# A macaron block on one core: its indirect gathers paced by the results of the expert loop

## The diff under test

One function call per batch becomes eight `fetch(f, b, j)` calls, one gather each, with waits or other work between them. In the first FFN, gather j of batch 0 waits for result 9 + j (`r_ev`). Batch 1 is fetched behind the loop (after the last down product), its gathers alternating with single `halved` or `weights` calls; batches 2 and 3 alternate with `weights` calls. In the second FFN batch 0 waits for result 9 + j; batch 1 for results 17 to 20, two gathers each; batch 2 for results 21 to 24, two each; batch 3 for `gu` 13 to 16, two each. Two landings move by one batch (with the waits of `xt_hi` and of the gathers that belong to them), and the additions of three half batches in the first FFN move later: batch 1's second half from the shared part to the start of attention, batch 2's to units 1 and 2, batch 3's to units 5 and 6.

```diff
+SLOW_FROM = 9
-LANDING = {(0, 0): 0, (0, 2): 1, (0, 3): 2, (1, 0): 0, (1, 1): 1}
+LANDING = {(0, 0): 0, (0, 2): 2, (0, 3): 3, (1, 0): 0, (1, 1): 1}
-COMBINE = {1: (2, 1), 2: (3, 0), 5: (3, 1)}
+COMBINE = {1: (2, 0), 2: (2, 1), 5: (3, 0), 6: (3, 1)}
-    def gather(f, b):
-        pool.wait_ge(s["gpos"], 2 * TOPK * QB // 2 * f + TOPK * (b + 1))
-        for k in range(TOPK):
-            for i in range(QB):
-                n = QB * b + i
-                nc.gpsimd.indirect_dma_start(
...
+    def fetch(f, b, j):
+        k, i = j // QB, j % QB
+        n = QB * b + i
+        nc.gpsimd.indirect_dma_start(
+            out=landing(m, f, b, k, i), out_offset=None, in_=m.y_tiles,
+            in_offset=bass.IndirectOffsetOnAxis(ap=m.gpos[:, k, n:n + 1], axis=0))\
+            .then_inc((m.y_first, m.y_in)[k][b], 16)
@@ stored: the wait for gpos moves here
+        pool.wait_ge(s["gpos"], TOPK * B * f + TOPK * (b + 1))
@@ pool_program, first FFN
     stored(0, 0)
     pool.wait_ge(s["gu"], 2)
-    gather(0, 0)
+    for j in range(TOPK * QB):
+        pool.wait_ge(s["r_ev"], SLOW_FROM + j)
+        fetch(0, 0, j)
     for kind, hh in values:
         scaled(0, kind, hh)
+    pool.wait_ge(s["r_dn"], NPAIR)
+    halved(0, *values[0])
     stored(0, 1)
     pool.wait_ge(s["r_xt"], MOST)
-    gather(0, 1)
-    pool.wait_ge(s["r_dn"], NPAIR)
-    for kind, hh in values:
-        halved(0, kind, hh)
-    weights(0, others[:5])
+    for j in range(TOPK * QB):
+        fetch(0, 1, j)
+        if j < HG - 1:
+            halved(0, *values[j + 1])
+        else:
+            weights(0, others[j - HG + 1:j - HG + 2])
     stored(0, 2)
-    pool.wait_ge(s["gu"], 4)
-    gather(0, 2)
-    weights(0, others[5:])
+    pool.wait_ge(s["gu"], 6)
+    for j in range(TOPK * QB):
+        fetch(0, 2, j)
+        weights(0, others[HG + 1 + j:HG + 2 + j])
     stored(0, 3)
-    pool.wait_ge(s["gu"], 6)
-    gather(0, 3)
-    weights(1, values)
+    pool.wait_ge(s["gu"], 8)
+    for j in range(TOPK * QB):
+        fetch(0, 3, j)
+        if j % 2:
+            weights(1, values[j // 2:j // 2 + 1])
@@ pool_program, second FFN
     stored(1, 0)
     pool.wait_ge(s["gu"], 2 * QB + 2)
-    gather(1, 0)
+    for j in range(TOPK * QB):
+        pool.wait_ge(s["r_ev"], NPAIR + SLOW_FROM + j)
+        fetch(1, 0, j)
     stored(1, 1)
     pool.wait_ge(s["gu"], 2 * QB + 4)
-    gather(1, 1)
+    for j in range(TOPK * QB):
+        pool.wait_ge(s["r_ev"], NPAIR + SLOW_FROM + 8 + j // 2)
+        fetch(1, 1, j)
     stored(1, 2)
     pool.wait_ge(s["r_xt"], NPAIR + MOST)
-    gather(1, 2)
+    for j in range(TOPK * QB):
+        pool.wait_ge(s["r_ev"], NPAIR + SLOW_FROM + 12 + j // 2)
+        fetch(1, 2, j)
     stored(1, 3)
     pool.wait_ge(s["r_dn"], 2 * NPAIR)
-    gather(1, 3)
+    for j in range(TOPK * QB):
+        pool.wait_ge(s["gu"], 3 * QB + 1 + j // 2)
+        fetch(1, 3, j)
@@ act_program
-        if ph == "a" and q in (1, 2):
-            act.wait_ge(s["comb0"], q + 2)
+        if ph == "a" and q in (2, 3):
+            act.wait_ge(s["comb0"], q + 1)
@@ dve_program, shared part of the first FFN
-    combine_half(0, 1, 1)
@@ dve_program, before attention unit 0
-    combine_half(0, 2, 0)
+    combine_half(0, 1, 1)
```

More of the change, by code:

```diff
@@ L519, in to_experts @@
                 in_=rows_of(q)[:, i, :], in_offset=None).then_inc(s["scat0" if q < QB - 1 else "scat_3"], 16)
-    def gather(f, b):
-        pool.wait_ge(s["gpos"], 2 * TOPK * QB // 2 * f + TOPK * (b + 1))
-        for k in range(TOPK):
-            for i in range(QB):
-                n = QB * b + i
-                nc.gpsimd.indirect_dma_start(
-                    out=landing(m, f, b, k, i), out_offset=None, in_=m.y_tiles,
-                    in_offset=bass.IndirectOffsetOnAxis(ap=m.gpos[:, k, n:n + 1], axis=0))\
-                    .then_inc((m.y_first, m.y_in)[k][b], 16)
+    def fetch(f, b, j):
[5 more added lines that the diff above has]
+            .then_inc((m.y_first, m.y_in)[k][b], 16)
     def stored(f, b):
```

## The computation

```
x = x + 0.5 * ffn(layernorm(x))
x = x + attention(layernorm(x))        # 16 heads of 128, MXFP4 codes * scales as weights
x = x + 0.5 * ffn(layernorm(x))        # the same weights as the first

ffn(h): logits = h @ router_w.T;  probs = softmax(logits);  top 2 of 16 experts per token, weights renormalised
        shared = (silu(h @ sg) * (h @ su)) @ sd                    # 256 wide, every token
        routed[token] += w_k * (silu(h @ gate[e]) * (h @ up[e])) @ down[e]   # 128 wide, the token's 2 experts
        return shared + routed
```

## The kernel as it stood

| | us |
|---|---|
| median of 3 runs (1221.42 to 1225.42) | 1223.41 |
| the profiled execution | 1227.2 |
| its span, first to last instruction | 1225.3 |
| PE busy, of the span | 1109.1 (91%) |
| DVE / ACT / POOL busy | 874.9 / 728.1 / 339.2 |
| mean granted TensorE clock | 0.953 |

### Its profile

One profiled execution on the slowest core, in us unless ns is written; L12 is line 12 of the kernel. 1 busy time (PEld: TensorE's weight loads), 2 busy tenths in 40 slices (PEclk: granted clock), 3 DMA queues, 4 the chain that ended last, 5 costly groups with the idle time before them and its releaser, 6 DMA issues. The chain is left out here.

```text
span 1225.3 us, 20307 instructions
## 1 busy us (share of the span) xinstructions
PE 1109.1 (91%) x6338; PEld 962.0 (79%) x6338; DVE 874.9 (71%) x1935; ACT 728.1 (59%) x1485; POOL 339.2 (28%) x402
## 2 busy tenths in 40 slices
PE   5568799899999999999999999999999999879856
PEld 5468777787878878888888888888888877669845
DVE  7764367778777787777877877778777777567326
ACT  4634445667666766776766767667677665335422
POOL 2722358400013553301243310133001043320242
PEclk9679899999999999999999999999999999979869
DMA  9858333100018914910373540001000022546433
GB/s 314 286 188 257 113 121 103 36 1 1 1 57 272 334 58 149 339 49 9 117 249 133 193 153 1 19 27 51 1 1 1 1 99 79 196 187 212 142 104 129
DMA packets 64503, 146.46 MB, mean 120 GB/s; under 512 B 7312, under 2 KB 48912, under 8 KB 63120
## 3 DMA queue, kind: packets, MB, share of 16 engines
q1 hardware_dynamic: 57808, 121.04, 29.5%
q0 software_dynamic: 6288, 18.88, 4.7%
q10 hardware_dynamic: 304, 5.24, 1.2%
HBM read 107.39 MB, written 78.91 MB: 152 GB/s over the span
## 5 line engine op out<-in xcount | busy, mean ns | idle before, releaser
L1528 PE MATMUL bank<-R 128*128 128x512 f32 (+2 forms) x1056 | 407.4, 386 | 36.6 <-DVE R L1198 9.5
L1530 PE MATMUL bank<-R 128*128 128x512 f32 (+2 forms) x1056 | 385.2, 365 | 0.5 <-issue 0.5
L1529 PE MATMUL bank<-R 128*128 128x512 f32 (+2 forms) x1056 | 384.5, 364 | 0.0
L1528 PEld LDWEIGHTS bank<-R 128*128 128x128 f32 x1056 | 209.4, 198 | 70.5 <-issue 27.8
L1530 PEld LDWEIGHTS bank<-R 128*128 128x128 f32 x1056 | 208.9, 198 | 29.5
L1529 PEld LDWEIGHTS bank<-R 128*128 128x128 f32 x1056 | 210.2, 199 | 23.1
L1350 DVE TENSOR_REDUCE soft<-bank 128x1 f32<-128x512 f32 x256 | 175.1, 690 | 71.6 <-PE bank L1530 67.2
L850 ACT ACTIVATE work<-bank,soft 128x512 f32<-128x512 f32 x256 | 175.4, 687 | 61.8 <-DVE soft L1350 61.6
L1343 DVE SCALAR_TENSOR_TENSOR R<-bank,bias,R 128x512 fp32r<-128x512 f32 x192 | 143.3, 748 | 67.9 <-ACT R L844 66.4
L861 ACT ACTIVATE R<-bank 128x512 fp32r<-128x512 f32 x256 | 139.3, 597 | 69.5 <-PE bank L1756 67.0
L1363 DVE TENSOR_TENSOR R<-bank,R 128x512 fp32r<-128x512 f32 x256 | 167.8, 679 | 6.7 <-ACT R L861 2.4
(11 more groups left out here) (158 smaller groups left out, 1586.6 us busy)
## 6 DMA issues: line engine op xcount, KB each, us to landing
xs_dram<-in_empty SPq DMA_DIRECT2D x16, 2176.0 KB, 12.4
work<-in_parts SPq DMA_DIRECT2D x64, 256.0 KB, 4.0
work<-in_ffn_w SPq DMA_DIRECT2D x34, 384.0 KB, 4.6
work<-xs_dram SPq DMA_DIRECT2D x96, 128.0 KB, 3.1
y_tiles<-work SPq DMA_DIRECT2D x48, 256.0 KB
w_dram<-work SPq DMA_DIRECT2D x16, 768.0 KB, 4.0
R<-w_dram SPq DMA_DIRECT2D x16, 768.0 KB
y_tiles<-in_empty ACTq DMA_DIRECT2D x2, 2176.0 KB
```

What stands on the lines that cost most here:

```text
L1528: nc.tensor.matmul(out, ah, bh, start=(i == 0 and first), stop=False)
L1529: nc.tensor.matmul(out, ah, bl, start=False, stop=False)
L1530: last = nc.tensor.matmul(out, al, bh, start=False, stop=(i == n - 1))
```

## Timing with the edit

Change in run time: -2.7%.

The changed kernel takes 1189.42 us (median of 4 runs, 1187.3 to 1192.46), the one before 1222.61 on the same chip: a ratio of 0.9727, 95% interval 0.97 to 0.9755. 1188 was predicted. The profiled execution is 1189.35 us, its span 1187.3, at a mean granted clock of 0.977 (0.953 before).

What follows compares the result with a forecast made beforehand. Bound by late semaphores during gather bursts in the expert loops: 44.0 us lost less 8.6 left by pacing gives 35.4 gained; 1227.2 - 35.4 = 1191.8 profiled, less 3.8 against the median 1188 us. Range 1174 to 1212.

Steps and rivals of the forecast that it cites:

- What bounds the kernel: In both expert loops, gathers following each other at once make semaphores seen late; not bandwidth; 16.5 and 27.5 us lost.
- What goes: All gather bursts inside the two expert loops disappear: up to 44.0 us gained, including time at half clock behind each.
- what pacing leaves: Loss remaining in the expert loops: 1 us first FFN, 2 us second, 5.6 for eight pairs; 8.6 together, bounds 0 to 25.
- The end: After the second FFN's last result, the last gathers land in time, margin 2.4 us: cost 0, up to 3, gain up to 2.
- Batch 1 moved behind the loop: First FFN: its gathers go ahead of weights for PE's first projections, with 10 us of cover; cost 0, at worst 8.0.
- Batches 2 and 3: First FFN: no bursts at the start of attention any more; gain 0 to 2.65 us for each of two, taken as 0.
- A: Rival, chance 0.14: pairs are bursts, close gathers keep their price in the loops, 25 us; 19 gained, total 1204 us.
- B: Rival, chance 0.06: spacing doesn't matter, each gather costs its 1.1 us alone too; 44 us lost as before, total 1223.
- C: Rival, chance 0.08: a hold has its own length whatever started it; at 5 us, 17 us slower, total 1240.
- The mark for the gathers: Sign of being right: gathers of batch 0 spaced 2.8 us.
- the marks of the loops: Signs of being right: first FFN's last result near 149 us instead of 164.26; second FFN's thirteen results in 33 to 42.
- Remote waits gone: Sign of being right: ACT's waits for "remote" updates, 13.0 us in all for its silu before, disappear.

Runs made afterwards that it cites:

- the burst of eight: Changed kernel with the eight gathers of the first FFN's batch 0 issued at once from result 9: its thirteen results 40.26 us (33.88 in the changed kernel), total 1200.94 us.
- the pairs: Changed kernel with the first FFN's batch 0 gathers in four groups of two, at results 9, 11, 13, 15: thirteen results 35.53 us, total 1195.5 us.
- the chain: Changed kernel with each gather of the first FFN's batch 0 waiting for the landing of the one before: thirteen results 34.38 us, total 1193.57 us.

## Review

### Why the prediction was right, and where it was not

- *What bounds the kernel* held. Bursts of gathers stopped the loops, not bytes: the eight in one burst bring 6.4 us back, sixteen plain DMAs nothing.
- *What goes* (44.0 us) held; 39.3 came, so 4.8 are left where *what pacing leaves* said 8.6. The first FFN's share was right (0.9 for 1). The second's was over-costed (3.9 for 7.6), and its reason was wrong in a point: "then GpSimd itself waits for a result, so a hold can't feed itself". It does not wait when it runs a result behind, and the eight pairs of batches 1 and 2 were not priced as what they became: batch 1's two fours (1.1 and 2.3 us), while batch 2's pairs became part of the run across the loop's end. The price of a true pair, 0.7, was close to the 0 to 0.6 measured.
- *The end* is the step that failed: cost 0, at most 3, and it was 5.2. The prediction saw sixteen gathers queued there and worked out only when their rows land (in time: the last additions began at 1181.70, 0.5 us of waiting ahead of them, as before). For holds it left 3 us without working them out. What came was a run of twelve across the loop's end, and late updates in the shared part's chain; with four and eight in its place the end took 29.3 and 29.5 us, and the median fell by 4. The eight of the kernel before had cost nothing visible there, so from the number of close gathers alone the 5.2 does not follow either.
- The two errors, 3.8 us too much and 5.2 too little, nearly cancel, and the 1.2 and 2.8 us before and between the loops, which lie within scatter, make up the rest. That the total came so close is luck.
- *Batch 1 moved behind the loop*: 0 was right. In the 88 us behind the first loop PE is busy 78.89 us, 78.62 before.
- *Batches 2 and 3*: 0 gained is compatible with what was seen, but the bound of 2.65 us a burst says little: the second burst, from 212.77 on, lay outside the stretch that it was read from, and bursts at another place of the same stretch cost 4.8.
- *Misread, without effect on the sum.* In the first FFN the first burst began 1.2 us ahead of the eleventh result, behind the tenth. The 1.13 us taken for the delay behind a lone gather stood behind three (1137.36, 1138.67, 1139.95); that a lone one costs nothing held all the same. And 16 x 1.26 + 1.7 - 4.5 is 17.4, not 18.6.
- *Rivals.* A: close gathers do have a price near 1 us in the loops, but only from the third of a run on. B fell by the burst of eight, C by the pairs and by the chain. The mark for the gathers, spaced 2.8, was met by the three last of batch 0 (123.87, 126.67, 129.47); the marks of the loops (last result near 149, thirteen in 33 to 42 us) by 147.49 and 36.96. "Remote waits gone" was met in the first loop but for one of 1.2 us; in the second ACT's silu still waited 8.9 us so.

### What to carry to other kernels

An operation that disturbs all engines while it repeats should be paced by the work it disturbs, one or two at a time; and the pace has to be something that is still to come when the issuing engine gets there, else the wait is satisfied and the burst is back. When such work is moved out of one stage, price it in the stage where it lands, by a row of that stage: eight gathers in a row cost 6 us and more in a loop, and nothing visible behind it. When a total agrees, compare the stages before believing the terms.

### What the runs showed of the hardware

Unbroken runs of GpSimd's gathers (128 rows of 1 KB each, one every 1.25 us) hold up PE, ACT and DVE together. In a loop with PE full a lone one costs 0, and a run its own length less 0.5 to 4 us (6.4 to 8.9 us for eight, 19.3 for sixteen); behind the loop eight cost nothing visible and twelve some 5 us. Runs of plain DMAs on the same engine, sixteen in 8.61 us to the same buffer, do not, nor do SP's. That gathers do what plain DMAs of the same bytes to the same places do not is shown; by what path they hold the updates is not. No run here told apart the reading of the row numbers, the writing of the addresses that follow from them, and the scattered rows themselves (the plain DMAs read 128 rows in order).
